# V stored for four token tiles at a time, tail rows cleared by scatter, routing spread over key steps

### What does this kernel compute?

```python
xn = layernorm(x)                         # x: 16 x 2048 x 1024, f16, no scale or bias
Q, K, V = xn @ qw, xn @ kw, xn @ vw       # 16 heads of 64
Q, K = rope(Q), rope(K)                   # rotary, pairs of channels
score = Q @ K.T / sqrt(1024)              # causal mask, softmax in f32
s = softmax(score) @ V @ ow
logits = xn @ Wg.T                        # 8 experts
vals, sel = top_k(logits, 2)              # two experts of each token
w = softmax(vals)
y = sum of w * (xn @ We[sel].T + be[sel]) # experts of 1024 x 1024
out = x + s * silu(y)
```

### What does the change do?

V is staged in buffers of four token tiles, two of them, one for each group in turn, laid out by head pair, tile and column; one transfer per group, issued by ScalarE, stores it. The buffers of K, Q and V of the two attention units move, and the half of the second unit's K that holds zeros is filled after the last barrier; unit 1 is loaded there too. Of the 71 row tiles only the last 7 are cleared by plain stores during setup; after the routing eight indirect scatters of zeros clear, for each expert, the 128 rows that end at the end of its part. The routing is a generator: one piece is issued at each attention step. Scatters start at step 44 and not 3, and their token tile is loaded 12 steps ahead. The gathers have six buffers of the second kind and not four, and are issued five tiles ahead and not four.

```diff
-        vt_st = [c16(198656 + 3072 * i, VF) for i in range(2)]
+        vt_st = [c16(o, 4 * VF) for o in (192512, 149504)]
...
-        kz = [[c16(131072 + 8192 * j + 4096 * i, S) for i in range(2)]
+        kz = [[c16(131072 + 18432 * j + 4096 * i, S) for i in range(2)]
               for j in range(2)]
-        qT = [c16(147456 + 4096 * i, S) for i in range(2)]
-        vS = [c16(155648 + 6144 * i, NTS * VP) for i in range(2)]
+        qT = [c16(139264 + 18432 * j, S) for j in range(2)]
+        vS = [c16(143360 + 18432 * j, NTS * VP) for j in range(2)]
...
-        y2b = [c32(167936 + 4096 * i, 1024) for i in range(4)]
+        y2b = [c32(167936 + 4096 * i, 1024) for i in range(6)]
...
         for j in range(2):
-            fill_const(kz[j][0][64:128, :], 0.0)
-            fill_const(kz[j][1][0:64, :], 0.0)
             fill_const(vt_st[j].rearrange("q (h w) -> q h w",
-                                          h=NHP)[:, :, 64:128], 1.0)
+                                          h=NHP * 4)[:, :, 64:128], 1.0)
+        fill_const(kz[0][0][64:128, :], 0.0)
+        fill_const(kz[0][1][0:64, :], 0.0)
+        for i in range(NE - 1):
+            r = (NSLOT - NE + 1 + i) * 128
+            dma("gpsimd", xs_sp[r:r + 128, :], zer[:, :], "szf",
+                waits=[("eP", zerd)])
         setup = C["eP"]
-
-        def zero_rows(i):
-            dma("gpsimd", xs_sp[i * 128:(i + 1) * 128, :], zer[:, :], "szf",
-                waits=[("eP", zerd)])
...
         def vg(g, ti):
             gt = g * 4 + ti
-            p = gt % 2
+            p = g % 2
             sv = "svs%d" % p
-            vo = vt_st[p].rearrange("q (h a d) -> q h a d", h=NHP, a=3)
+            vo = vt_st[p].rearrange("q (h t a d) -> q h t a d", h=NHP, t=4,
+                                    a=3)[:, :, ti, :, :]
...
-            dma("sync", v_sp[gt // NTS, :, :, gt % NTS, :].rearrange(
-                "h q w -> q h w"),
-                vt_st[p].rearrange("q (h w) -> q h w", h=NHP), sv,
-                waits=[("eA", vev)])
             if ti == 3:
...
+                t0 = gt % NTS - 3
+                dma("scalar", v_sp[gt // NTS, :, :, t0:t0 + 4, :].rearrange(
+                    "h q t w -> q h (t w)"),
+                    vt_st[p].rearrange("q (h w) -> q h w", h=NHP), sv,
+                    waits=[("eA", C["eA"])])
...
-                if g >= 1:
-                    for i in range(2):
-                        if zrow < NSLOT:
-                            zero_rows(zrow)
-                            zrow += 1
...
             if g == 5:
                 load_unit(0)
-                load_unit(1)
...
+        rt = {}
+
+        def routing():
...
+            yield
+            top(lgall[:, :], oh1, v1a, r256[0], edt)
+            yield
...
+            for k in (1, 2, 4, 8, 16):
+                yield
...
+            yield
+            V(lambda e: e.tensor_scalar(r8[5][:, :], tend[:, :], 128.0, None,
+                                        op0=ALU.mult))
+            V(lambda e: e.tensor_tensor(
+                r8[5][:, :], r8[5][:, :],
+                rowid[:, :].broadcast_to([128, 8]), op=ALU.subtract))
+            V(lambda e: e.tensor_scalar(r8[0][:, :], r8[1][:, :], 0.5, 65536.0,
+                                        op0=ALU.is_lt, op1=ALU.mult))
+            V(lambda e: e.tensor_add(r8[5][:, :], r8[5][:, :], r8[0][:, :]))
+            V(lambda e: e.tensor_copy(zidx[:, :], r8[5][:, :]))
...
+        def zero_tails(k):
+            W("gpsimd", lambda e: e.indirect_dma_start(
+                out=xs_sp[:, :],
+                out_offset=bass.IndirectOffsetOnAxis(ap=zidx[:, k:k + 1],
+                                                     axis=0),
+                in_=zer[:, :], in_offset=None,
+                bounds_check=last_row(e), oob_is_err=False),
+              waits=[("eV", rt["r"]), ("szf", C["szf"])], inc="szt", amt=16)
+
+        def xg_load(t):
             q = t % 4
             dma("sync", xg[q][:, :], xn_sp[t * 128:(t + 1) * 128, :],
                 "sxg%d" % q,
-                waits=xn_done + [("ssc%d" % q, C["ssc%d" % q])])
-            ws = [("sxg%d" % q, C["sxg%d" % q]), ("eV", route),
-                  ("szf", C["szf"])]
+                waits=proj_done + [("ssc%d" % q, C["ssc%d" % q])])
+
+        def dispatch(t):
+            q = t % 4
+            ws = [("sxg%d" % q, 16 * (t // 4 + 1)), ("eV", rt["r"]),
+                  ("szt", 16 * NE)]
...
+            if t + 4 < NT:
+                later.append((cur_n[0] + 4, xg_load, t + 4))
...
+        W("gpsimd", None, waits=seq_done[1])
+        fill_const(kz[1][0][64:128, :], 0.0)
+        fill_const(kz[1][1][0:64, :], 0.0)
+        kz1_set = C["eP"]
...
+        load_unit(1)
...
-            for t in range(4):
+            for t in range(5):
                 g_gather(t)
...
-            if t + 4 < NT:
-                later.append((cur_n[0] + 4, g_gather, t + 4))
+            if t + 5 < NT:
+                later.append((cur_n[0] + 5, g_gather, t + 5))
...
+        ROUTE_END = 34
+        for k in range(NE):
+            later.append((ROUTE_END + k // 2, zero_tails, k))
+        for t in range(4):
+            later.append((ROUTE_END - 8 + t, xg_load, t))
         for t in range(NT):
-            later.append((3 + 4 * t, dispatch, t))
+            later.append((ROUTE_END + 10 + 4 * t, dispatch, t))
+        router = routing()
...
         for n in range(N + LAG):
             cur_n[0] = n
+            next(router, None)
```

More of the change, by code:

```diff
@@ L130, in build_nc @@
     idn_h = dram("c_idn", [128, 128], F16, EI)
+    rid_h = dram("c_rid", [128, 1], F32, EI)
     rc_h = dram("c_rt", [128, 8 + NSLOT * 8], F32, EI)
@@ L227, in build_nc @@
         r8 = [tmp(8) for i in range(6)]
+        rowid = tmp(1)
         v1a, v2a, dst, edt, dent, w1t, w2t = [tmp(NT) for i in range(7)]
@@ L237, in build_nc @@
         pos2i = sbt("pos2i", [128, NT], I32)
+        zidx = sbt("zidx", [128, 8], I32)
         eidx = sbt("eidx", [1, NSLOT + 1], I32)
@@ L251, in build_nc @@
                "bar_vector", "bar_scalar", "bar_tensor", "bar_gpsimd",
[L252 removed]
+               "scst", "swg", "swq", "swk", "swv", "scs", "srt", "szf", "szt",
                "sx0", "sx1", "sx2", "sx3", "sn0", "sn1", "sn2", "sn3",
@@ L302, in build_nc @@
         dma("sync", rtc[:, :], rc_h[:, :], "srt")
+        dma("sync", rowid[:, :], rid_h[:, :], "srt")
         cst = C["scst"]
@@ L496, in load_unit @@
             r0 = hp * 128
-            fre = seq_done[s] + ([("eP", setup)] if hu < 2
-                                 else [("eT", tok[("qkv_free", b)])])
+            fre = list(seq_done[s])
+            if hu < 2:
+                fre += [("eP", setup if hu == 0 else kz1_set)]
+                fre += seq_done[1] if hu == 1 else []
+            else:
+                fre += [("eT", tok[("qkv_free", b)])]
             for p2 in range(2):
@@ L566, in build_nc @@
         g3 = gl.rearrange("q (t s e) -> q t s e", s=3, e=8)
[L568 to L577, removed]
-            V(lambda e: e.scalar_tensor_tensor(
[L579 to L625, removed]
@@ L635, in build_nc @@
[L635 to L655, removed]
-          waits=[("eV", C["eV"])], inc="eA")
@@ L657, in build_nc @@
-        V(lambda e: e.tensor_scalar(dent[:, :], edt[:, :], 1.0, None,
-                                    op0=ALU.add), waits=[("eA", C["eA"])])
-        V(lambda e: e.reciprocal(w1t[:, :], dent[:, :]))
-        V(lambda e: e.tensor_mul(w2t[:, :], edt[:, :], w1t[:, :]))
-        V(lambda e: e.tensor_copy(w116[:, :], w1t[:, :]))
-        V(lambda e: e.tensor_copy(w216[:, :], w2t[:, :]))
-        V(lambda e: e.tensor_copy(w132[:, :], w116[:, :]))
-        V(lambda e: e.tensor_copy(w232[:, :], w216[:, :]))
@@ L665, in build_nc @@
-        V(lambda e: e.tensor_tensor(d3(wm32[:, :]), d3(oh2),
-                                    bc(w232[:, :]), op=ALU.mult))
-        V(lambda e: e.tensor_tensor(d3(l2a[:, :]), d3(oh1),
-                                    bc(w132[:, :]), op=ALU.mult))
-        V(lambda e: e.tensor_add(wm16[:, :], wm32[:, :], l2a[:, :]))
-        wm_rdy = C["eV"]
-        for j in range(2):
-            PW = PCs[j].bitcast(F16)
-            W("tensor", lambda e, j=j, PW=PW: e.transpose(
-                PW[:, 0:128], wm16[:, j * 128:(j + 1) * 128], idn[:, :]),
-              waits=[("eV", wm_rdy)], inc="eT")
-            W("vector", lambda e, j=j, PW=PW: e.tensor_copy(
-                wmS[j][:, :], PW[:, 0:128]), waits=[("eT", C["eT"])],
-              inc="eV")
-            dma("sync", wmT_sp[:, j * 2048:(j + 1) * 2048].rearrange(
-                "e (t q) -> t e q", q=128), wmS[j][:, :], "swm",
-                waits=[("eV", C["eV"])])
@@ L682, in build_nc, with top @@
-        tok[("pc", 0)] = tok[("pc", 1)] = C["eV"]
-        def dispatch(t):
+        rt = {}
+        def routing():
+            V(lambda e: e.tensor_add(d3(lgall[:, :]), g3[:, :, 0, :],
+                                     g3[:, :, 1, :]),
```

(147 more changed lines are left out.)

12 lines of the change are left out of this document (1 added, 11 removed).

### What did one profiled run look like?

How to read it: one execution, slowest core, us unless ns; L and a number is a source line. 1 busy time by engine, 2 the same in 40 slices (tenths; PEclk the granted TensorE clock), 3 DMA queues, 4 the chain that set the end, 5 groups by cost and what they waited for, 6 DMA issues and landing times.

```text
span 1899.8 us, 21879 instructions; the slowest of 8 cores (1868.6 to 1899.8 us)
## 1 busy us (share of the span) xinstructions
PE 1389.2 (73%) x6324; PEld 578.2 (30%) x6324; DVE 664.8 (35%) x1021; ACT 812.3 (43%) x1027; POOL 534.4 (28%) x612
## 2 busy tenths in 40 slices
PE   1876676687853645647799899999989478876568
PEld 0333332233421211212234344434434123321123
DVE  2652562464442000101123223233233255555226
ACT  2211221222103534547855555555555346656640
POOL 2442543433322534333211111111111423333210
PEclk9988988889986867678999999999999698895689
DMA  8244543545323867675745536446354856744227
GB/s 251 78 129 132 179 136 118 177 127 141 99 67 78 190 151 176 144 179 105 125 114 144 140 122 161 100 164 165 101 163 132 284 157 215 238 146 150 75 88 251
DMA packets 227583, 279.87 MB, mean 147 GB/s; under 512 B 121280, under 2 KB 170432, under 8 KB 227208
## 3 DMA queue, kind: packets, MB, share of 16 engines
q1 hardware_dynamic: 190784, 192.72, 34.0%
q0 software_dynamic: 36688, 85.75, 17.9%
HBM read 141.00 MB, written 135.59 MB: 146 GB/s over the span
## 4 chain that ended last, share of the span: by engine, by line
PE 41%; DMA 18%; ACT 10%; POOL 9%; DVE 8%; issue 8%; SPq 7%; DVEq 0%; POOLq 0%; ACTq 0%
PE PC L753 12%; PE PV L956 8%; PE PC L885 6%; ACT AR L931 6%; DMA AR<-xn_sp 4%; PE PA L921 4%; SPq L268 4%; PE PB L921 4%; DMA k_sp<-AR 3%; DMA v_sp<-AR 3%; SPq L267 3%; POOL AR L938 3%; PE PC L457 2%; DMA q_sp<-AR 2%; PE PA L413 2%
## 5 line engine op out<-in xcount | busy, mean ns | idle before, releaser
L956 PE MATMUL PV<-AR 128*128 128x512 f16 (+3 forms) x1280 | 375.9, 379 | 195.3 <-POOL AR L938 145.1
L931 ACT ACTIVATE AR<-PA 128x1024 f16<-128x1024 f32 x320 | 299.8, 937 | 292.8 <-PE PA L921 292.0
L938 POOL TENSOR_TENSOR AR<-AR,tri 128x256 f16<-128x256 f16 x256 | 179.9, 716 | 698.0 <-ACT AR L931 691.6
L931 ACT ACTIVATE AR<-PB 128x1024 f16<-128x1024 f32 (+1 forms) x320 | 271.9, 850 | 153.9 <-PE PB L921 133.7
L753 PE MATMUL PC<-wcol,AR 128*128 x1136 | 264.3, 387 | 23.7 <-DVE AR L771 11.8
L956 PEld LDWEIGHTS PV<-AR 128*128 128x128 f16 x1280 | 120.3, 103 | 368.5 <-issue 281.6
L921 PE MATMUL PA<-AR 128*128 128x512 f16 (+1 forms) x640 | 197.6, 393 | 34.2 <-ACT AR L931 32.1
L771 DVE COPY AR<-PC 128x512 f32<-128x512 f32 x142 | 96.7, 691 | 343.0 <-PE PC L753 261.2
L457 PE MATMUL PC<-AR 128*128 128x512 f16 x512 | 133.1, 420 | 79.0 <-ACT AR L465 79.0
L921 PE MATMUL PB<-AR 128*128 128x512 f16 (+2 forms) x640 | 180.1, 366 | 5.5 <-ACT AR L931 5.5
L435 POOL TENSOR_TENSOR AR<-AR 128x512 f16<-128x512 f32 x64 | 81.1, 1267 | 329.4 <-DVE AR L428 267.7
(11 more groups left out here) (104 smaller groups left out, 1138.6 us busy)
## 6 DMA issues: line engine op xcount, KB each, us to landing
y_sp<-AR SPq DMA_DIRECT2D x71, 512.0 KB, 2.9
xs_sp<-AR POOLq DMA_DIRECT2D x71, 256.0 KB, 4.8
AR<-x_c SPq DMA_DIRECT2D x64, 256.0 KB, 6.1
wcol<-we POOLq DMA_DIRECT2D x16, 1024.0 KB, 12.1
out_c<-AR SPq DMA_DIRECT2D x32, 512.0 KB, 4.0
v_sp<-AR SPq DMA_DIRECT2D x32, 384.0 KB, 5.1
AR<-v_sp SPq DMA_DIRECT2D x16, 768.0 KB, 8.7
xn_sp<-AR SPq DMA_DIRECT2D x32, 256.0 KB, 6.8
```

Of the source, the lines that this page charges most:

```text
L931: W("scalar", lambda e, PS=PS, sb=sb, w0=w0: e.activation(vw_(expb[sb], w0, 512), vw_(PS, w0, 512), AF.Exp, scale=SC), waits=[("eT", C["eT ...
L938: W("gpsimd", lambda e, sb=sb, w0=w0: e.tensor_mul(vw_(expb[sb], w0, w0 + 128), vw_(expb[sb], w0, w0 + 128), tri[:, :].unsqueeze(1).broadc ...
L956: last=last: e.matmul(PV2[:, 512 * p2 + w0:512 * p2 + 512], vS[b][:, kc * VP + p2 * 64:kc * VP + p2 * 64 + 128], expb[sb][:, 512 * p2 + w0 ...
```

### What were the times without the change?

| what | value |
| --- | --- |
| time, median of 3 runs | 1916.07 us (1912.84 to 1972.86) |
| the profiled execution's own time | 1901.32 us |
| its span, slowest core | 1899.8 us (cores 1868.6 to 1899.8) |
| TensorE busy | 1389.2 us (73%) |
| ScalarE busy | 812.3 us (43%) |
| VectorE busy | 664.8 us (35%) |
| GpSimd busy | 534.4 us (28%) |
| DMA traffic | 279.87 MB in 227583 packets, 121280 of them under 512 B |

### Faster or slower?

Change in run time: -8.4%.

The kernel after the change takes 1750.65 us (median of 3 runs, 1749.42 to 1759.1) against 1916.07 us before: a ratio of 0.9157, with a 95% interval of 0.9089 to 0.9225. The profiled execution spans 1749.1 us on its slowest core, 1899.8 before.

A forecast was written before the change was run, and what follows sets the result against it. The prediction took waits for V copies in the projections, for tiles and masks in early attention, and for routing as the bounds: 1916 - 60 - 60 - 20 = 1776 us, range 1725 to 1845 us.

The forecast's parts named there:

- The first step of the forecast: Projections: four-tile, double-buffered V staging gives each store a whole group of time, ending nearly all of the 79 us wait.
- That term: Projections: 60 us saved from the ended V wait, with VectorE and the rotary chain then binding sooner.
- The clearing of the row tiles: Projections: the clearing of all 71 row tiles leaves this stage; no separate size given.
- Tiles asked for twelve steps ahead: First attention steps: earlier tile loads save 60 us, of 76 us at the pace of the best 40 us.
- The routing: Before the first transposes of attention: routing put between steps and so out of the way gives another 20 us.
- The token gathers one step further ahead: Last stage: token gathers issued one step further ahead, put at nothing.
- The rival by which the time goes by DMA alone: Prefetched tiles stay late behind weight loads, scatters queue up, VectorE takes most of V's wait; about 1885 us, no separate chance.

### Why was the prediction right in time, and where its reasons failed?

The forecast was 1776 us with a range of 1725 to 1845 us. The kernel took 1750.65 us, faster as forecast and 25 us below the likeliest case.

The main cause: V's stores stood in SyncE's in-order queue behind the stores of the last K pieces, which wait for GpSimd's sums, and the two small buffers did not outlast the delay. TensorE waited 79.0 us for V's copies in the projections of the kernel before, and its granted clock there was 0.89; after the change the wait is gone, the clock is 0.99 and the projections are 92.1 us shorter, of 150.7 us in all. With the V part put back alone the kernel took 1798.6 us against 1750.7. With small buffers and single stores as before, but issued from ScalarE's queue, it took 1748.9 and 1752.2 us.

1. The first step of the forecast said that nearly all of the 79 us would end, since only two small buffers stand between ScalarE and the store. The wait did end; of its cause only half was named, and the late issue of the store was missed. Two small buffers are enough if the store leaves at once: ScalarE then waited 1.7 us for stores in all, in a kernel without the clearing of the row tiles. In one group (512 tokens) of the kernel before, V's first tile was ready at 289.65 us and its store was issued at 301.81 us, behind a K store whose sum ended on GpSimd at 300.0 us. Four-tile buffers hide the same delay from the other side: with them and SyncE's queue the projections were as short (460.2 us to the last V matmul, 460.3 with ScalarE's queue).

2. That term was put at 60 us, since VectorE would "bind sooner". It measured 92.1 us on the slowest core, 85.4 as median of the cores. TensorE's wait for VectorE's products hardly grew (32.0 before and 31.9 us after in one bank, 12.3 and 13.8 us in the other), so next to nothing was given back. The clock came on top and was not in the sum: about as many matmuls kept TensorE busy for 336.0 us before and 318.0 us after. 79 us of waits and 18 us of clock, less 5.2 us by which the first wait at the start was longer (42.6 for 37.4 us) and 1.5 us in the second bank, make 90 of the 92.1 us. The granted clock of a stretch is a mean of the two levels, 1.2 and 2.4 GHz. In one group TensorE stood idle for 15.12 us, and the next 16 matmuls took 5.33 us, against 3.61 us for the 16 ahead of the gap: a long wait is paid for once as idle time and again as slow matmuls. Behind the eight waits for V the eight sets of 16 matmuls took 46.4 us, where 3.61 us each would make 28.9 us; that is 17.5 of the 18 us. The Trainium skill, "TensorE: Matmul & The Clock Gate", section Part 1: The HAM clock gate, says that an idle engine is given the lower clock and a busy one the higher. The trace agrees, with 5.33 us behind the gap and 3.61 us ahead of it.

3. The clearing of the row tiles was said to leave the stage too, and no price was given. It is worth some 36 us or nothing, depending on V. With V's stores in SyncE's queue, the last V matmul starts at 545.7 us in the kernel before and at 509.2 us in the changed kernel with its V part put back, which lacks the clearing. TensorE's wait for V was 14.2 to 15.4 us in each of the four groups in which 64 of the 71 row tiles were cleared, and 5.9 to 6.2 us in the same groups without the clearing. In one such group GpSimd's sum waited 6.50 us for a K store to land, 0.23 us without the clearing, and V's store freed its buffer 9.1 us after its issue, 5.9 us without. So the stores of zeros made K's and V's stores land later, and GpSimd also spent 1.1 us on issuing each pair; how the delay divides between the two was not tried. With the V part made, the kernel with all 71 stores back took 1749.8 us, no more than without.

4. Tiles asked for twelve steps ahead were to give 60 us in the early attention steps. They gave 27.5 us on the slowest core, 31.9 us as median. The mechanism holds: with each tile asked for at its scatter's step again, the kernel took 1786.1 us, and the stage 363.6 us against 328.3. The term was too large, because the pace of the best 40 us of the kernel before was taken for the whole stage, while the same stage has to carry the expert weights. On one core GpSimd still waited 77.1 us for tiles and TensorE 79.0 us for masks, with the DMA engines 86% busy (68% before). With the weight loads cut to an eighth, GpSimd waited for no tile, the wait for masks was 10.0 us, and the stage took 266.4 us on cores where it had taken 325.3. The forecast did name the weight loads as a limit, and took off 16 us for them and the later start of the scatters; it should have taken off some 45. Part of the shortfall is also the routing, which the change moved into these steps: with the routing as one block again they took 311.1 us, 49 us less than before the change.

5. The routing was to give 20 us. The stretch between the last V matmul and the first score fell by 24.4 us, and with the routing as one block again the kernel took 1772.5 us, 22 us more. The size is right for the whole kernel. It is a net: the block lengthens the stretch by 30.8 us, and the attention steps behind it are 17.2 us shorter as median of the cores, but only 7.4 us on the slowest core, which sets the time.

6. The token gathers one step further ahead were put at nothing. The rest of the kernel is 6.7 us shorter, 6.0 as median; what of that is theirs was not tried.

So the two errors of size, 32 us too little in the projections and some 30 us too much in the attention steps, nearly cancelled; that the time came within 25 us of the forecast is luck in this part. What is left of the 25 us is the sum of the spans (150.7 us against 140 forecast) and the difference between the timed runs before (1916.07 us) and the profiled one (1901.32 us), from whose rows the terms were taken. The rival by which the time goes by DMA alone and ends near 1885 us did not come true: the early attention steps are limited by DMA, and took 59 us less with the weight loads cut to an eighth, but the projections, which gained most, are not (46% busy before, 36% after).

### What carries over to other kernels?

When a copy waits for a store to free its buffer, look first at when the store was issued and at what stands ahead of it in its queue: if the queue is in order and the entry ahead waits for another engine, another queue costs no memory, and here it gave the whole gain while no other stores filled the DMA engines; deeper buffers on that queue gave it with such stores too. Price an idle gap of TensorE with its clock, which makes the matmuls behind it slower. Do not take the pace of the best stretch for a whole stage before looking at what other transfers the stage has to carry.

### What did the runs show of the hardware?

- The queue that issues a transfer mattered although the bytes and the DMA engines are the same: single V stores from SyncE's queue against ScalarE's made 1798.6 us and 1748.9 to 1752.2 us, with a median of 4.4 us from issue to landing of V's transfers in both. The Trainium skill, "DMA: Bandwidth & Descriptors", section Issuing engines are not separate DMA queues, says that several issuing engines save only issue time on the sequencer. The transfers were no faster here either; but more than issue time was saved, namely the time behind another store that waited for GpSimd's sum, some 48 us.
- 64 additional stores of 256 KB (16.8 MB) during the projections cost nothing measurable once V's buffers were deep (1749.8 against 1750.65 us), although the DMA share of the first 460 us was 0.52 and not 0.40 and V's 1.5 MB stores took 11.1 us to land and not 5.9. With two small buffers and V's stores in SyncE's queue, TensorE's wait for V was 14.2 to 15.4 us in a group with such stores and 5.9 to 6.2 us in the same group without them.
- In early attention the transfers took more of the engines' time when they were closer together: 52.8 MB at 67% of 359.4 us is 241 us of engine time before, 55.9 MB at 86% of 325 us (474 to 799 us) is 280 us after, 16% more time for 6% more bytes. What slowed the packets was not tried.
- A wait called "issue" in the list of waits may be a wait for another engine: 45.5 us on one core stood under that name, and the timeline shows the longest of them, 14.67 us, ending with a GpSimd mask, where the list of another core puts 79.0 us to the masks.
